# The values of the next batch, one chunk of 128 keys at a time, spread over all eight slots of a cross-attention layer

## What was changed

Values are made a chunk at a time. Slots 0 to 5 make one chunk each at their end. Slot 6 makes two chunks between its transposes and its weighted sum and one at its end, slot 7 one before its weighted sum and two at its end. Unit 4 uses bank 5, the bank of the keys, and the broadcast of the reciprocal row sums (`spread`) moves from bank 6 to bank 5. ScalarE and VectorE split units 0, 1, 2, 3 and 5 in slots 2, 4, 6, 7 and 0, and unit 4 at the end of slot 7.

```diff
@@ -52,7 +52,11 @@
 K_N = {t: n for n, t in enumerate(sorted(K_AT))}
 K_FIRST = [(0, 0), (0, 1), (0, 2), (1, 0), (1, 1), (1, 2)]
 MC = 12
-V_AT = {0: 0, 1: 1, 2: 2, 3: 3, 6: 4, 7: 5}
+
+V_MID = {6: [(3, 0), (3, 1)], 7: [(4, 1)]}
+V_END = {0: [(0, 0)], 1: [(0, 1)], 2: [(1, 0)], 3: [(1, 1)], 4: [(2, 0)], 5: [(2, 1)], 6: [(4, 0)], 7: [(5, 0), (5, 1)]}
+V_BANK = [6, 6, 6, 6, 5, 6]
+V_SPLIT = {2: 0, 4: 1, 6: 2, 7: 3, 0: 5}
 V_NEEDS = [1, 2, 2, 3, 3, 3]
 V_FREES = [2, 4, 6]
 HPB = P // PW
@@ -814,7 +818,7 @@
                                e == 0, e == DH - 1)
                 mm.then_inc(s["zkp"], 1)
 
-            def values(b, n, bank):
+            def values(b, n, bank, chunks=(0, 1)):
 
                 pe.wait_ge(s["zch"], 3 * b + V_NEEDS[n])
                 if zero(b):
@@ -823,14 +827,15 @@
                         pe.wait_ge(s["zcl"], 1)
                 else:
                     pe.wait_ge(s["zcl"], 3 * b + V_NEEDS[n] - 2)
-                for k in (0, 1):
+                for k in chunks:
                     c = 2 * n + k
                     m = P if c < CH - 1 else TAIL
                     v = slice(P * c, P * c + m)
                     for e in range(DH):
                         mm = three(pe, ps[0:m, bank, D * k:D * (k + 1)], ct[:, 0, e, v], ct[:, 1, e, v],
                                    wv_s[:, e, 0, :], wv_s[:, e, 1, :], e == 0, e == DH - 1)
-                mm.then_inc(s["zvp"], 1)
+                if 1 in chunks:
+                    mm.then_inc(s["zvp"], 1)
 
             def scores(b, t, g):
                 pe.wait_ge(s[f"k3_in{t}"], 80 * (b + 1))
@@ -877,6 +882,17 @@
                                    start=a == 0, stop=a == 1)
                 mm.then_inc(s["zrb"], 1)
 
+            def pieces(b, chunks):
+
+                for u, k in chunks:
+                    if k == 0 and V_BANK[u] == 5:
+
+                        pe.wait_ge(s["zks"], 6 * (b + 2))
+                    if k == 0 and V_BANK[u] == 6:
+
+                        pe.wait_ge(s["zvl"], 6 * (b + 1) + (u if u < 5 else 4))
+                    values(b + 1, u, V_BANK[u], (k,))
+
             def slot(b, t, n, kind):
                 g = SLOTS * b + t
                 later = not zero(b)
@@ -887,7 +903,14 @@
                 if t in K_AT and kind != "plain":
                     u = K_N[t]
                     pe.wait_ge(s["zks"], 6 * (b + 1) + u)
+                    if t == 0:
+
+                        pe.wait_ge(s["zvl"], 6 * b + 5)
+                    if t == 5 and later:
+                        pe.wait_ge(s["zre"], b)
                     keys(b + 1, u, *K_AT[t], 5)
+                if kind != "plain":
+                    pieces(b, V_MID.get(t, ()))
                 if t or later:
                     if t == 4 and kind == "full":
                         pe.wait_ge(s["stat_row"], b + 3)
@@ -897,16 +920,13 @@
                 if t == 3 and kind == "full":
                     pe.wait_ge(s["zoc"], g)
                     turn_stats(b + 2)
-                if t in V_AT and kind != "plain":
-                    u = V_AT[t]
-                    pe.wait_ge(s["zvl"], 6 * (b + 1) + u)
-                    if t == 6 and later:
-                        pe.wait_ge(s["zre"], b)
-                    values(b + 1, u, 6)
+                if kind != "plain":
+                    pieces(b, V_END[t])
                 if t == 4 and later:
+
                     if kind != "plain":
-                        pe.wait_ge(s["zvl"], 6 * (b + 1) + 4)
-                    spread(b - 1, 6)
+                        pe.wait_ge(s["zks"], 6 * (b + 1) + 5)
+                    spread(b - 1, 5)
                 if kind == "plain" and t == SLOTS - 1:
                     pe.wait_ge(s["zks"], 6 * B)
                     spread(b, 5)
@@ -1332,14 +1352,16 @@
             def slot(b, t, n, kind):
                 g = SLOTS * b + t
                 later = not zero(b)
-                u_last = V_AT.get((t - 1) % SLOTS)
+                u_last = V_SPLIT.get(t)
+                if t == 5 and later:
+                    spread(b - 1, 5)
                 if t or later:
                     high_probs(g - 1, 2)
                 if u_last is not None and (t or later) and not (kind == "plain" and t):
 
                     if u_last == 0 and later:
                         act.wait_ge(s["zpv"], SLOTS * b)
-                    values(b + 1 if t else b, u_last, 1 - n if t else n, 6)
+                    values(b + 1 if t else b, u_last, 1 - n if t else n, V_BANK[u_last])
                 if t in K_AT and kind != "plain":
                     u = K_N[t]
                     act.wait_ge(s["zkl"], 6 * (b + 1) + u - 4)
@@ -1354,6 +1376,8 @@
                     output(g - 1)
                 high_probs(g, 0)
                 high_probs(g, 1)
+                if t == SLOTS - 1 and kind != "plain":
+                    values(b + 1, 4, 1 - n, V_BANK[4])
                 if kind == "full":
                     if t == 3:
                         turn_stats(b + 2)
@@ -1362,8 +1386,6 @@
                         ct_high(b + 2, 1)
                     if t == 7:
                         ct_high(b + 2, 2)
-                if t == 5 and later:
-                    spread(b - 1, 6)
                 if kind == "plain" and t == 3:
                     act.wait_ge(s["wo_in"], 16 * 8)
                     for p in range(PAIRS):
```

## The program it belongs to

```python
def _L0_xattn_ref(hidden_states, audio_kv, audio_attention_mask, Wq, Wk, Wv, Wo, ln_gamma, ln_beta, gate):
    a = _layer_norm(audio_kv, ln_gamma, ln_beta)
    Q = (hidden_states @ Wq.T).reshape(B, Tt, HEADS, HEAD_DIM).transpose(0, 2, 1, 3)
    K = (a @ Wk.T).reshape(B, Ta, HEADS, HEAD_DIM).transpose(0, 2, 1, 3)
    V = (a @ Wv.T).reshape(B, Ta, HEADS, HEAD_DIM).transpose(0, 2, 1, 3)
    scores = jnp.einsum('bhtd,bhsd->bhts', Q, K) * scale
    scores = jnp.where(mask, scores, jnp.float32(-jnp.inf))
    attn = jax.nn.softmax(scores, axis=-1)
    out = jnp.einsum('bhts,bhsd->bhtd', attn, V)
    out = out.transpose(0, 2, 1, 3).reshape(B, Tt, D)
    out = out @ Wo.T
    return hidden_states + jnp.tanh(gate) * out
```

## The kernel as it stood

| what | value |
|---|---|
| time, median of 3 runs | 1800.22 us (1797.16 to 1800.27) |
| profiled execution | 1804.22 us, span 1802.4 us |
| TensorE (PE) busy | 1669.6 us, 93% of the span |
| VectorE (DVE) busy | 1208.9 us, 67% |
| ScalarE (ACT) busy | 1044.2 us, 58% |
| GpSimd (POOL) busy | 903.7 us, 50% |
| chain that ended last, by engine | PE 68%, DVE 9%, ACT 2% |
| 200 to 240 us: PE, DVE, ACT busy | 35.65, 32.29, 28.29 of 40 us |
| 200 to 240 us: granted TensorE clock | 1.00 |

### Its profile

One profiled execution on the slowest core, in us unless ns is written; L12 is line 12 of the kernel. 1 busy time (PEld: TensorE's weight loads), 2 busy tenths in 40 slices (PEclk: granted clock), 3 DMA queues, 4 the chain that ended last, 5 costly groups with the idle time before them and its releaser, 6 DMA issues.

```text
span 1802.4 us, 36838 instructions
## 1 busy us (share of the span) xinstructions
PE 1669.6 (93%) x12520; PEld 1570.6 (87%) x12520; DVE 1208.9 (67%) x2340; ACT 1044.2 (58%) x2023; POOL 903.7 (50%) x655
## 2 busy tenths in 40 slices
PE   3889888897799999999999999999999999999997
PEld 3677777786689999999999998889999999999986
DVE  5677777767356766766766767466676677677674
ACT  2566666676263655655656656545665655556563
POOL 4555655542145445545545548444653554454483
PEclk8999999999699999999999999899999999999998
DMA  8777666646222102111111104221121121120031
GB/s 243 200 198 171 164 172 160 174 112 163 84 77 71 39 32 69 49 33 59 59 47 36 68 23 141 59 84 41 36 70 36 35 70 36 35 70 1 2 89 41
DMA packets 109995, 150.81 MB, mean 84 GB/s; under 512 B 25540, under 2 KB 95684, under 8 KB 109828
## 3 DMA queue, kind: packets, MB, share of 16 engines
q1 hardware_dynamic: 108484, 142.45, 28.1%
q10 hardware_dynamic: 1344, 6.19, 0.9%
HBM read 108.32 MB, written 3.42 MB: 62 GB/s over the span
## 4 chain that ended last, share of the span: by engine, by line
PE 68%; DVE 9%; ACT 2%; issue 2%; DMA 0%; SPq 0%; POOL 0%; DVEq 0%; ACTq 0%; POOLq 0%
PE ps L769 11%; PE ps L771 11%; PE ps L770 10%; PE ps L1023 8%; PE ps L1027 8%; PE ps L1025 8%; PE ps L958 3%; PE ps L1003 1%; DVE ar L1848 1%; DVE ar L1854 1%; PE ps L960 1%; PE ps L990 1%; PE ps L996 1%; DVE neg L1738 1%; ACT prob L1297 1%
## 5 line engine op out<-in xcount | busy, mean ns | idle before, releaser
L721 POOL TENSOR_TENSOR rr<-ar,rr 125x512 fp32r<-125x512 f32 x336 | 455.1, 1390 | 414.7 <-ACT rr L1481 399.6
L1023 PE MATMUL ps<-cx,rr 125*128 125x258 f32 x1344 | 395.4, 294 | 0.0
L1027 PE MATMUL ps<-cx,rr 125*128 125x258 f32 x1344 | 379.2, 282 | 0.0
L1025 PE MATMUL ps<-cx,rr 125*128 125x256 f32 x1344 | 379.1, 282 | 0.0
L769 PE MATMUL ps<-rr,ct 128*125 128x256 f32 x1152 | 329.7, 286 | 4.8 <-DVE ar L1905 3.0
L771 PE MATMUL ps<-rr,ct 128*125 128x256 f32 x1152 | 324.7, 282 | 0.0
L770 PE MATMUL ps<-rr,ct 128*125 128x256 f32 x1152 | 324.2, 281 | 0.0
L1468 ACT ACTIVATE ar<-ar 125x512 f32<-125x512 f32 x336 | 209.0, 627 | 91.7 <-DVE ar L1905 66.7
L1025 PEld LDWEIGHTS ps<-cx,rr 125*128 125x128 f32 x1344 | 254.7, 189 | 0.0
L1027 PEld LDWEIGHTS ps<-cx,rr 125*128 125x128 f32 x1344 | 254.7, 189 | 0.0
L1023 PEld LDWEIGHTS ps<-cx,rr 125*128 125x128 f32 x1344 | 253.6, 189 | 0.1
(11 more groups left out here) (210 smaller groups left out, 3746.5 us busy)
## 6 DMA issues: line engine op xcount, KB each, us to landing
raw_t<-in_ctx_t SPq DMA_DIRECT2D x24, 1500.0 KB, 6.3
k<-khl SPq DMA_DIRECT2D x192, 187.5 KB
raw<-in_ctx SPq DMA_DIRECT2D x16, 1500.0 KB
raw<-in_ctx SPq DMA_DIRECT2D x8, 1408.0 KB
raw<-stat_scratch ACTq DMA_DIRECT2D x7, 750.0 KB, 3.9
w_raw<-in_wq SPq DMA_DIRECT2D x32, 128.0 KB, 2.3
w_raw<-in_wk SPq DMA_DIRECT2D x32, 128.0 KB, 2.2
qo<-in_wqt SPq DMA_DIRECT2D x32, 128.0 KB, 2.6
```

The costliest lines, as they stand in the source:

```text
L721: pool.tensor_tensor(group(p[:, 1, :, :], u, k), x, f(group(p[:, 0, :, :], u, k)), ALU.subtract)\
L1023: pe.matmul(ps[:, bank, 0:D + 2], hi, cx[0:KC, c, 0:D + 2], start=c == 0, stop=False, skip_group_check=True)
L1025: pe.matmul(ps[:, bank, 0:D], hi, cx[0:KC, c, D + 2:CW], start=False, stop=False, skip_group_check=True)
L1027: mm = pe.matmul(ps[:, bank, 0:D + 2], lo, cx[0:KC, c, 0:D + 2], start=False, stop=c == CH - 1, skip_group_check=True)
```

## Measured

Change in run time: +0.72%.

The changed kernel takes 1813.31 us (median of 7 runs, 1804.02 to 1822.54), the kernel before 1800.27 us (median of 7 runs): the ratio is 1.0072, with a 95% interval of 1.0054 to 1.0091. The prediction was 1791 us, faster.

The account below looks back on a forecast made before the run. In the first layer TensorE was taken to set the pace, held up by VectorE. Filling gaps gains 2.1 us a batch, 14.8 us at best in seven; six tenths, 9 us, gives 1791 us, range 1777 to 1803 us.

Parts of the forecast that it names:

- Two chunks in the gap of slot 6: Slot 6, between transposes and weighted sum: two chunks of values would cover TensorE's wait of 1.36 us.
- One chunk in the gap of slot 7: Slot 7, in the like gap: one chunk of values would cover about 0.75 us of TensorE's wait.
- the predicted 2.1: Gaps of slots 6 and 7 together: filling them would gain 2.1 us a batch, 14.8 us at best over seven batches.
- Slots 0 to 3 would not become shorter by all that they lose: Slots 0 to 3 each give up one chunk; doubted to shorten in full, so six tenths of the gain was taken.
- the loop of the prediction: Row maximum, softmax, output copy, collapse and low halves: a loop almost as long as the slot, soon holding shorter TensorE slots.
- The way to the other side: ScalarE ends slots 6 and 7, slots 4 and 5 grow 0.75 us: batches lose about 1 us, 1807 us; slower overall 0.17.

## Afterwards

### Why the prediction was wrong

**Two chunks in the gap of slot 6 were to cover its 1.36 us: this step failed, and it is the main cause of the slower time.** It took the filler for work that can start at once. The two chunks are those of unit 3, they go into bank 6, and bank 6 is free only when unit 2 has been split. After the change that split lies in slot 6 too, on VectorE, behind the row maximum (1.71 us) and the very third of low halves for which the weighted sum had been waiting. In the trace of the changed kernel TensorE waits 2.68 us there, with the weighted sum behind it; over seven batches 18.8 us, and slot 6 takes 8.54 instead of 6.85 us. With nothing but the split of unit 2 moved to the end of slot 5, the wait fell to 3.7 us in all, slot 6 to 6.38 us, and the kernel went from 0.72% slower than before to 0.41% faster (ratio 0.9959, interval 0.9942 to 0.9977). The diff shows the trap: the table of chunks puts unit 3 in slot 6, the table of splits puts unit 2 in slot 6, and both have bank 6.

The waiting chunk also holds up what it has no part in: in the batch at 210 us of the changed kernel the low halves that the weighted sum needs ended near 214.1 us, the weighted sum started at 216.32. Before the change eight of its twelve matmuls had run ahead of the wait; now all stand behind the filler. This agrees with the Trainium skill, "PSUM — Partial Sum Buffer", section "Engine vs sequencer instructions", by which matmuls start and complete in program order.

**One chunk in the gap of slot 7 was to cover about 0.75 us of the wait: right.** The wait ahead of the weighted sum there fell from 1.22 to 0.50 us, and the slot holds three chunks in 5.93 us where it had held two in 5.92. With the split of unit 2 moved early, slots 6 and 7 together hold six chunks in 6.38 + 5.93 = 12.3 us, where they held four in 6.85 + 5.92 = 12.8. Four chunks are 3.0 us, six 4.5 us; that is 1.5 us more work in 0.5 us less time, 2.0 us a batch and close to the predicted 2.1. In these two slots the value of the gaps was rightly read; what was not asked is whether the filler was ready.

**Slots 0 to 3 would not become shorter by all that they lose: right.** They lose four chunks, 3.0 us. Slots 0 to 2, which lose three of them or 2.25 us, became 1.3 us shorter; slot 3 differs too much from batch to batch to be priced. Only part of the reason was named. It was to be a loop of row maximum, softmax, output copy, collapse and low halves. From the row maximum of slot 1 to that of slot 2 VectorE took 5.64 us in the changed kernel, about as long as the slot, without waiting for another engine, but 2.05 us of them were the layer norm's statistics, which the loop of the prediction did not contain. TensorE's wait for low halves at the start of slot 3 grew from 1.1 to 1.3 us before to 1.8 to 2.0 us. The loop by itself showed where the kernel before had unit 4 moved into the middle of slot 6: the gap was gone, but the next row maximum came only 5.30 us after the last, slot 7 took back 0.87 of the 1.50 us, and the time did not move clear of its interval (ratio 1.0005, interval 0.9987 to 1.0023).

**The way to the other side, ScalarE's context splits and the new evictions in slots 6 and 7, at 1807 us: the place was right in part, the cause was not.** In slot 6 ScalarE did not hold the others; it waited 2.45 us for TensorE's weighted sum. Slot 7 did not grow (5.93 us against 5.92). Slot 4 did grow by its chunk (0.73 us), slot 5 did not (5.37 us against 5.45). That 1807 us lies nearer to the measured time than 1791 is luck.

**The sum.** At the full clock a batch lost 1.7 us in slot 6 and 0.7 in slot 4 and won 1.3 in slots 0 to 2, 0.3 in slot 3 and 0.1 in slot 5: about 0.7 us, an estimate of some 5 us in seven batches. The measured loss is 13 us beside the first seven runs of the kernel before, and 9.7 us beside its 25 later runs (1803.61 us). The rest goes with the granted clock, 0.969 in the median run of the changed kernel and 0.976 in that of those 25 runs. Time and clock move together: ten of the 25 runs had 0.975 or less and took 1805.0 us on average, nine had 0.977 or above and took 1800.0. At a like clock the two kernels stand close to the 5 us: the one run of the changed kernel at 0.978 took 1804.0 us. In its trace, 6.4 of the 9.4 us by which the first layer is longer lie in the first batch, where the clock stood at 0.50 in parts of slots 3, 4 and 6. That the long wait is what lowers the clock was not tried by itself, and it stays open; the clock moves from run to run in all of these kernels.

Nor do the slots give the whole gain of the kernel with the split of unit 2 moved early: 0.5 us a batch or 3.6 us in seven, of 7.5 us measured, at a median clock of 0.974. In the one trace of the kernel before, three slots 6 lost about 1.5 us each to the lower clock, which these sums leave out, and with the early split none did; whether this is the rest stays open.

### What to carry to other kernels

Before a gap on one engine is filled, ask what the filler itself waits for, its output buffer above all: here both releases came from VectorE, and the filler's came 0.6 us after the one that ended the gap. A filler in program order turns its own wait into one of all that stands behind it. When work moves to another slot, the table of who frees its buffer has to move with it.

### What the runs showed of the hardware

After one of the seven waits of 2.68 us the clock of TensorE fell. Two stretches of the changed kernel, the wait and what came soon after it (PE, weight load, DVE, ACT and POOL busy, granted clock, DMA share, GB/s), and the weighted sum in the second:

```profile
107.00:109.80 2.80, 0.12 (x2) 0.04 (x1) 2.71 (x3) 2.16 (x3) 2.80 (x1) 1.00 0.62 131
110.85:114.05 3.20, 3.20 (x19) 3.20 (x18) 0.00 (x0) 0.00 (x0) 0.00 (x0) 0.50 0.83 173
```

```profile
111.75 2.44 PE L874 MATMUL ps<-pt,v 128*66 128x224 f32 x12
```

At 0.50, the lower of the two levels (1.2 GHz), the twelve matmuls took 2.44 us; at 1.00 (2.4 GHz), after the same wait in the batch at 210 us, they took 1.40. The clock fell while the engine was busy again, not in the wait. In the other six batches it stood at 1.00 in slot 6. In the kernel before it fell too, in three slots 6, with shorter waits in them (0.5 and 1.4 us); this is one of the three:

```profile
360.00:365.00 5.00, 4.25 (x25) 4.28 (x26) 2.27 (x6) 4.14 (x7) 1.82 (x3) 0.66 0.95 204
```

Where it fell, slot 6 took 1.4 to 1.6 us longer (9.90 us against 8.54 in the changed kernel, 8.43 against 6.85 before), and which batches it fell in was not the same from one kernel's trace to the next. The Trainium skill, "TensorE: Matmul & The Clock Gate", section "HAM oscillation — how this bites in real kernels", tells of a kernel whose waits throw the engine back to the half rate in each iteration. The trace here agrees in kind only: the clock fell after one of seven such waits and stayed at 1.00 after the other six.
